# A gated-delta kernel: diagonal blocks copied by ScalarE, masked once by VectorE, and a new order of all engines

### Which function is being tuned?

```python
mixed = lax.conv_general_dilated(mixed, conv_w, ...)   # 4 taps, causal, per channel
mixed = jax.nn.silu(mixed)
...
def step(state, ts):
    q_t, k_t, v_t, g_t, b_t = ts
    state = state * g_t
    kv_mem = einsum('bhk,bhkv->bhv', k_t, state)
    delta = b_t * (v_t - kv_mem)
    state = state + einsum('bhk,bhv->bhkv', k_t, delta)
    o_t = einsum('bhk,bhkv->bhv', q_t, state)
    return (state, o_t)
...
core = core * rsqrt(mean(core * core) + EPS) * (1 + norm_w) * silu(z)
out = einsum('bsv,hv->bsh', core, W_out)
```

### What was edited?

`dve_inv0` made four masked products, each on one quarter of the partitions, from `a_t` into `blk_t`. Now ScalarE copies the four 32-column blocks (`act_blk`, new), and VectorE multiplies all of `blk_t` by the mask in place, once. A semaphore `blk_copied` is between them. The convolution is unchanged. The orders of the pieces in all five step functions are changed; the pieces themselves are as they were.

```diff
@@ -391,7 +391,7 @@
         kg_ready kk_ready qk_ready qkm_ready gm_ready d_ready decay_ready at_ready
         attn_ready gate2_ready inv_ready ks_ready qs_ready r_ready tr_ready u_ready ktu_ready
         s_ready oq_ready au_ready o_ready oss_ready gate3_ready state_zero wo_ready nw_ready rr_ready ot_ready
-        g_ready op_ready acc_done zeroed gsplit_step""".split()
+        g_ready op_ready acc_done zeroed gsplit_step blk_copied""".split()
     s = {n: sem(n) for n in names}
     m16s, later = junk[:, 0:B32], junk[:, B32:B32 + 1]
     for n in ("inv_pe", "inv_dv", "inv_act", "inv_pw"):
@@ -763,10 +763,8 @@
 
     def dve_inv0(dve, it):
 
-        wait(dve, s["at_ready"], it, GC, GC)
-        for rows in quarter:
-            last = dve.tensor_tensor(blk_t[rows, :, :], a_t[rows, :, rows], every(m16)[rows], ALU.mult)
-        last.then_inc(s["inv_dv"], 1)
+        wait(dve, s["blk_copied"], it, 1, 1)
+        dve.tensor_tensor(blk_t[:, :, :], blk_t[:, :, :], every(m16), ALU.mult).then_inc(s["inv_dv"], 1)
 
     def dve_blk(dve, it):
         dv(dve, it, 1)
@@ -814,6 +812,13 @@
         for rows in (quarter[1], quarter[3]):
             last = dve.tensor_scalar(left[rows, :, 0:B32], p32[rows], -1.0, None, ALU.mult)
         last.then_inc(s["inv_dv"], 1)
+
+    def act_blk(act, it):
+        wait(act, s["at_ready"], it, GC, GC)
+        wait(act, s["inv_dv"], back(it, 1), NDV, 9)
+        for rows in quarter:
+            last = act.activation(blk_t[rows, :, :], a_t[rows, :, rows], ACT.Copy)
+        last.then_inc(s["blk_copied"], 1)
 
     def act_pw1(act, it):
         wait(act, s["inv_dv"], it, NDV, 4)
...
     def pe_step(pe, i1, i2, i3, i4):
...
+        if i1:
+            pe_project(pe, i1, 1)
+        if i3:
+            pe_qs(pe, i3, 2)
             pe_tr(pe, i3, 2, 0)
             pe_tr(pe, i3, 2, 1)
-            pe_qs(pe, i3, 2)
+        if i2:
+            pe_inv(pe, i2, 1)
+        if i1:
+            pe_project(pe, i1, 2)
+        if i2:
+            pe_inv(pe, i2, 2)
+        if i4:
+            pe_out(pe, i4, 1, i2)
+        if i2:
+            pe_inv(pe, i2, 3)
+        if i1:
+            pe_project(pe, i1, 3)
+        if i2:
+            pe_inv(pe, i2, 4)
+        if i3:
             pe_ktu(pe, i3, 2, 0)
-        if i2:
-            pe_inv(pe, i2, 4)
-        if i3:
+            pe_au(pe, i3, 2)
             pe_ktu(pe, i3, 2, 1)
-            pe_au(pe, i3, 2)
         if i2:
             pe_inv(pe, i2, 5)
         if i3:
+            pe_z(pe, i3, 0, i1)
             pe_ks(pe, i3, 3, 0)
             pe_ks(pe, i3, 3, 1)
         if i2:
             pe_inv(pe, i2, 6)
-        if i3:
+            pe_inv(pe, i2, 7)
+        if i3:
+            pe_qs(pe, i3, 3)
             pe_tr(pe, i3, 3, 0)
             pe_tr(pe, i3, 3, 1)
-            pe_qs(pe, i3, 3)
-        if i2:
-            pe_inv(pe, i2, 7)
+        if i2:
+            pe_inv(pe, i2, 8)
         if i3:
             pe_ktu(pe, i3, 3, 0)
             pe_ktu(pe, i3, 3, 1)
             pe_au(pe, i3, 3)
         if i2:
-            pe_inv(pe, i2, 8)
+            pe_inv(pe, i2, 9)
         if i3:
             pe_z(pe, i3, 1, i1)
         if i2:
-            pe_inv(pe, i2, 9)
-        if i4:
-            pe_out(pe, i4, 1, i2)
-        if i2:
             pe_inv(pe, i2, 10)
...
     def dve_step(dve, i1, i2, i3, i4):
...
```

More of the change, by code:

```diff
@@ L1064, in sp_step @@
     def sp_step(sp, i1, i2, i3, i4):
+        if i4:
+            sp_wout(sp, i4)
         if i1:
@@ L1068, in sp_step @@
             sp_zweights(sp, i3)
-        if i4:
-            sp_wout(sp, i4)
     def pe_step(pe, i1, i2, i3, i4):
@@ L1075, in pe_step @@
             pe_decay(pe, i2, 1)
-            pe_ktrans(pe, i2)
         if i4:
@@ L1079, in pe_step @@
         if i2:
-            pe_qtrans(pe, i2)
+            pe_ktrans(pe, i2)
         if i3:
@@ L1084, in pe_step @@
             pe_qs(pe, i3, 0)
+        if i2:
+            pe_qtrans(pe, i2)
+        if i3:
             pe_tr(pe, i3, 0, 0)
@@ L1091, in pe_step @@
             pe_ktu(pe, i3, 0, 1)
-            pe_au(pe, i3, 0)
-            pe_ks(pe, i3, 1, 0)
         if i2:
@@ L1096, in pe_step @@
         if i3:
+            pe_ks(pe, i3, 1, 0)
             pe_ks(pe, i3, 1, 1)
@@ L1101, in pe_step @@
             pe_tr(pe, i3, 1, 0)
-            pe_qs(pe, i3, 1)
             pe_tr(pe, i3, 1, 1)
@@ L1105, in pe_step @@
             pe_vtrans(pe, i2, 1)
+            pe_qk(pe, i2)
+        if i3:
+            pe_au(pe, i3, 0)
+        if i2:
+            pe_kk(pe, i2)
         if i3:
             pe_ktu(pe, i3, 1, 0)
-        if i2:
[L1109 to L1112, removed]
+            pe_qs(pe, i3, 1)
+            pe_ktu(pe, i3, 1, 1)
         if i4:
@@ L1115, in pe_step @@
         if i3:
-            pe_ktu(pe, i3, 1, 1)
+            pe_au(pe, i3, 1)
+            pe_ks(pe, i3, 2, 0)
+            pe_ks(pe, i3, 2, 1)
         if i1:
-            pe_project(pe, i1, 2)
+            pe_project(pe, i1, 1)
         if i3:
-            pe_ks(pe, i3, 2, 0)
-            pe_au(pe, i3, 1)
+            pe_qs(pe, i3, 2)
+            pe_tr(pe, i3, 2, 0)
+            pe_tr(pe, i3, 2, 1)
         if i2:
@@ L1124, in pe_step @@
         if i1:
-            pe_project(pe, i1, 3)
+            pe_project(pe, i1, 2)
         if i2:
             pe_inv(pe, i2, 2)
-        if i3:
-            pe_ks(pe, i3, 2, 1)
-            pe_z(pe, i3, 0, i1)
+        if i4:
+            pe_out(pe, i4, 1, i2)
         if i2:
             pe_inv(pe, i2, 3)
-        if i3:
-            pe_tr(pe, i3, 2, 0)
-            pe_tr(pe, i3, 2, 1)
-            pe_qs(pe, i3, 2)
-            pe_ktu(pe, i3, 2, 0)
+        if i1:
+            pe_project(pe, i1, 3)
         if i2:
@@ L1140, in pe_step @@
         if i3:
+            pe_ktu(pe, i3, 2, 0)
+            pe_au(pe, i3, 2)
             pe_ktu(pe, i3, 2, 1)
-            pe_au(pe, i3, 2)
         if i2:
@@ L1164, in pe_step @@
         if i2:
-            pe_inv(pe, i2, 9)
-        if i4:
-            pe_out(pe, i4, 1, i2)
-        if i2:
             pe_inv(pe, i2, 10)
     def act_step(act, i1, i2, i3, i4):
-        if i1:
-            act_wsplit(act, i1, 0)
         if i2:
@@ L1176, in act_step @@
         if i1:
+            act_wsplit(act, i1, 0)
             act_wsplit(act, i1, 1)
@@ L1179, in act_step @@
             act_decay(act, i2, 1)
+            act_ksquares(act, i2)
         if i3:
-            act_zsplit(act, i3, 0)
-            act_zsplit(act, i3, 1)
-        if i2:
[L1184 to L1188, removed]
             act_u(act, i3, 0, 0)
@@ L1193, in act_step @@
             act_qsquares(act, i2)
-        if i3:
-            act_u(act, i3, 1, 0)
         if i1:
-            act_wsplit(act, i1, 3)
             act_raw(act, i1, 0)
         if i3:
+            act_oq(act, i3, 0)
+            act_u(act, i3, 1, 0)
             act_u(act, i3, 1, 1)
@@ L1202, in act_step @@
         if i1:
+            act_wsplit(act, i1, 2)
+            act_wsplit(act, i1, 3)
+        if i3:
+            act_zsplit(act, i3, 0)
+        if i2:
+            act_blk(act, i2)
+        if i1:
             act_raw(act, i1, 1)
-            act_raw(act, i1, 2)
+        if i3:
+            act_u(act, i3, 2, 0)
         if i2:
             act_pw1(act, i2)
+        if i3:
+            act_oq(act, i3, 2)
+            act_zsplit(act, i3, 1)
+        if i2:
+            act_pw2(act, i2)
+        if i1:
+            act_raw(act, i1, 2)
+        if i3:
+            act_u(act, i3, 2, 1)
         if i1:
@@ L1210, in act_step @@
             act_osquares(act, i3, 0)
-        if i2:
-            act_pw2(act, i2)
+            act_osquares(act, i3, 1)
+            act_osquares(act, i3, 2)
+            act_ztanh(act, i3, 0)
         if i1:
             act_tanh(act, i1, 0)
[L1215 to L1221, removed]
             act_tanh(act, i1, 1)
         if i3:
-            act_osquares(act, i3, 2)
+            act_oq(act, i3, 3)
             act_u(act, i3, 3, 0)
             act_u(act, i3, 3, 1)
-            act_oq(act, i3, 3)
         if i2:
@@ L1231, in act_step @@
             act_osquares(act, i3, 3)
-            act_ztanh(act, i3, 1)
         if i2:
@@ L1236, in act_step @@
             act_tanh(act, i1, 2)
+        if i3:
+            act_ztanh(act, i3, 1)
+        if i1:
             act_tanh(act, i1, 3)
@@ L1247, in dve_step @@
             dve_resid(dve, i3, 0, 1)
[L1248 to L1251, removed]
         if i4:
@@ L1254, in dve_step @@
         if i1:
-            dve_wsplit(dve, i1, 2)
+            dve_wsplit(dve, i1, 1)
         if i3:
@@ L1258, in dve_step @@
             dve_state(dve, i3, 0, 1)
-            dve_o(dve, i3, 0)
             dve_resid(dve, i3, 1, 0)
@@ L1267, in dve_step @@
             dve_v(dve, i2, 1)
+            dve_qkm(dve, i2)
         if i3:
-            dve_state(dve, i3, 1, 0)
-        if i1:
-            dve_wsplit(dve, i1, 3)
+            dve_o(dve, i3, 0)
         if i2:
-            dve_qkm(dve, i2)
```

(63 more changed lines are left out.)

### Where does the old version spend its time?

How to read it: one execution, slowest core, us unless ns; L and a number is a source line. 1 busy time by engine, 2 the same in 40 slices (tenths; PEclk the granted TensorE clock), 3 DMA queues, 4 the chain that set the end, 5 groups by cost and what they waited for, 6 DMA issues and landing times. The chain is left out here.

```text
span 3133.2 us, 107579 instructions
## 1 busy us (share of the span) xinstructions
PE 2781.2 (89%) x43962; PEld 2255.5 (72%) x43962; DVE 2387.5 (76%) x4885; ACT 1398.5 (45%) x4111; POOL 1918.3 (61%) x2484
## 2 busy tenths in 40 slices
PE   3689999999999999999999999999999999439993
PEld 2577777777777777777777777777777777328872
DVE  3588888998998899898999898888899886411112
ACT  2355555555555555555555555455555554101110
POOL 2667677777777777776777777677777773330003
PEclk9699999999999999999999999999999999569997
DMA  2000000000000000000000000000000000222222
GB/s 104 15 3 6 12 6 12 6 12 6 13 6 13 6 13 6 13 6 13 6 13 6 13 6 13 6 13 6 13 6 13 6 6 3 81 79 88 87 87 89
DMA packets 44107, 70.93 MB, mean 23 GB/s; under 512 B 3952, under 2 KB 32752, under 8 KB 42992
## 3 DMA queue, kind: packets, MB, share of 16 engines
q1 hardware_dynamic: 35312, 50.59, 5.0%
q0 software_dynamic: 3072, 8.39, 0.8%
q10 hardware_dynamic: 5248, 5.24, 0.5%
HBM read 47.44 MB, written 16.78 MB: 20 GB/s over the span
## 5 line engine op out<-in xcount | busy, mean ns | idle before, releaser
L550 DVE SCALAR_TENSOR_TENSOR v_s<-raw,conv_w,v_s 128x512 f32<-128x512 f32 x256 | 318.1, 1262 | 2.4
L490 ACT ACTIVATE raw<-bank 128x512 f32<-128x512 f32 x256 | 152.5, 596 | 371.7 <-PE bank L460 371.7
L950 ACT ACTIVATE u_sb<-bank,k_g 128x128 f32<-128x128 f32 x512 | 167.5, 367 | 279.5 <-PE bank L943 279.1
L587 POOL TENSOR_TENSOR g_m<-upto,g_hl 128x1024 fp32r<-128x1024 f32 x128 | 266.7, 2104 | 2.5 <-POOL g_hl L581 0.4
L664 POOL TENSOR_SCALAR k_d<-k_n,gate 128x128 f32<-128x128 f32 x512 | 263.0, 531 | 0.0
L1053 PE MATMUL bank<-gated,wo_sb 128*128 128x512 f32 x512 | 247.0, 605 | 0.9 <-issue 0.9
L460 PE MATMUL bank<-x_hi,w_hi 128*128 128x512 f32 x512 | 226.4, 442 | 10.7 <-DVE w_lo L440 7.2
L768 DVE TENSOR_TENSOR blk_t<-a_t,m 32x256 f32<-32x256 f32 x256 | 223.5, 873 | 4.7
L985 DVE SCALAR_TENSOR_TENSOR state<-state,gate,bank 128x128 f32<-128x128 f32 x512 | 164.6, 332 | 79.3 <-PE bank L969 79.3
L1808 POOL DMA_INDIRECT y_g<-expert_rows,get_u x32 | 30.3, 947 | 310.1 <-DMA expert_rows<-y_sb 300.6
L935 DVE SCALAR_TENSOR_TENSOR resid<-bank,gate,v_n 128x128 f32<-128x128 f32 x512 | 159.8, 342 | 72.2 <-issue 38.4
(11 more groups left out here) (263 smaller groups left out, 8306.5 us busy)
## 6 DMA issues: line engine op xcount, KB each, us to landing
w_sb<-w SPq DMA_DIRECT2D x16, 1024.0 KB, 9.1
w_sb<-w_heads SPq DMA_DIRECT2D x16, 512.0 KB, 4.2
slot_rows<-oacc SPq DMA_DIRECT2D x5, 1024.0 KB, 8.0
d_sb<-slot_rows SPq DMA_DIRECT2D x8, 640.0 KB, 10.8
expert_rows<-y_sb ACTq DMA_DIRECT2D x8, 640.0 KB, 9.2
w_sb<-w_heads SPq DMA_DIRECT2D x16, 256.0 KB, 3.0
wo_sb<-w_out SPq DMA_DIRECT2D x16, 256.0 KB, 2.6
x_all<-x SPq DMA_DIRECT2D x4, 512.0 KB, 5.2
```

The lines of the kernel that those rows point to most:

```text
L550: dve.scalar_tensor_tensor(out=conv_out(it, j), in0=raw[:, j, k:k + GT], scalar=conv_w[:, j, k:k + 1], in1=conv_out(it, j), op0=ALU.mult, ...
L587: pool.tensor_tensor(g_m[:, n, :, :], upto[:, :].unsqueeze(1).to_broadcast([P, NU, T]), g_hl[:, n, g_of(it) * NU:(g_of(it) + 1) * NU].unsq ...
L950: act.activation(u_sb[:, r, :], scan_cols(r, 1), ACT.Copy, scale=k_g[:, ring(it, 2), c, r:r + 1]).then_inc(s["u_ready"], 1)
```

### How long did it take before?

| | before |
|---|---|
| median of three runs | 3131.8 us |
| profiled execution, own time | 3134.93 us |
| its span in the trace | 3133.2 us |
| TensorE busy, whole span | 2781.2 us, 89% |
| VectorE busy | 2387.5 us, 76% |
| ScalarE busy | 1398.5 us, 45% |
| GpSimd busy | 1918.3 us, 61% |
| mean granted TensorE clock | 0.961 |

### Faster or slower?

Faster: a run takes 3.8% less time than it did.

The changed kernel takes 3012.36 us (median of four, 3011.18 to 3014.06), beside 3132.03 us for the kernel before in the same comparison: 119.7 us less, a ratio of 0.9621 with a 95% interval of 0.9604 to 0.9638. The range of 3005 to 3145 us holds it, near its lower end; the gain was forecast at 59 us and is twice that.

The account below looks back on a forecast made before the run. TensorE and VectorE were both taken as near their limit, TensorE waiting mostly for VectorE. Terms 0.5 + 0.27 + 0.5 - 0.35 = 0.92 us a step, times 64 is 59 us: 3131.8 - 59 = 3073 us, range 3005 to 3145.

Parts of the forecast that it names:

- The block term: Block products ahead of TensorE's inverse: 0.5 us a step from the first stage's wait, 0.5 from VectorE's other savings.
- the first inverse stage's wait: TensorE's first inverse stage waits 1.04 us a step for the blocks; half, 0.5 us, was taken as gone.
- VectorE's other savings: Of VectorE's other 2.1 us a step, a quarter, 0.5 us, was to reach the end through shorter hand-overs.
- room for the copies: ScalarE, busy only 626 of 1200 us, was to gain four copies, about 1.7 us a step.
- The order term: Decay products' wait for the accumulation goes, 0.27 us a step gained; inverse stages 6 and 7 back to back, 0.35 charged.
- The way to slower: Two block hand-overs, ScalarE's strict order and exposed stages 6 to 9: net 0.4 us more a step, 3157 us; slower 0.22.

### Why was the prediction wrong?

**What bounds the kernel.** Forecast were 59 us less, measured 119.7. The prediction called TensorE and VectorE both nearly full, with TensorE waiting for VectorE. This held. The main cause of the 119.7 us is that VectorE had been holding TensorE up in every step of the pipeline, and both halves of the change cut its time: from 35.65 to 30.31 us a step of 39.68 and 37.85. The block change alone, in the old orders, takes 57.4 us off; the new orders alone 42.1; the remaining 20 come only with both. For the block half the cause is shown: with one product in place of four and no copies, three quarters of the diagonal blocks being left out, the old kernel gained 63.4 us, and with the three left-out products done after all, at the end of the step where nothing reads their result, it gained only 11.6, so it was VectorE's time and not the wait for the blocks. For the orders VectorE's shorter time is measured, but only about 15 of their 42 us are tied to it by a run.

**The block term.** It was priced at 0.5 us a step from the first inverse stage's wait and 0.5 from VectorE's other savings, 64 us over 64 steps. Measured in the old orders 57 us, in the new ones 79 (3091.15 to 3012.36). The size was right, but in part by luck: half of the first stage's wait of 1.04 us was expected to stay, and all of it went, in either order, while of the rest of VectorE's saving, also priced at 0.5, little came through in the old orders, where TensorE's idle time fell by 0.86 us in all. VectorE was to lose 2.6 us a step and lost 2.0 in the old orders and 1.5 in the new. Its share of the steady part was forecast at about 84 per cent (the forecast's own numbers give 83); with the block change alone it was 86.8, in the changed kernel 80. The product was charged at 0.88 us and took 0.46 in the changed kernel: the 0.88 us of the four products before was itself lengthened by GpSimd (0.50 us each in the new orders, the same instruction).

**ScalarE.** That it has room for the copies was right. They took 0.41 us each, and copies and hand-over together cost 5.9 us in the old orders.

**The order term: the step that failed.** The prediction counted the new orders at 0.27 us a step gained (TensorE's decay products no longer wait for VectorE's accumulation) and 0.35 lost (inverse stages 6 and 7 stand back to back, with a VectorE addition between them), so at nothing, 5 us to the bad. They gain 42.1 us alone and 63.5 on top of the block change, 0.66 to 0.99 us a step. Both named waits went the way that was told: the first is gone, the second is there at 0.53 us. What was missed is of two kinds. First, VectorE's instructions were costed at the durations of the old trace, as if these were theirs. They depended on what GpSimd ran beside them: the v convolutions took 1.30 us beside the `g_m` products and take 0.75 without, the q convolutions 1.18 and 0.74, the k convolutions went the other way, 0.80 to 1.38. The orders alone cut VectorE by 3.8 us a step without removing an instruction. Second, only TensorE's visible idle time was counted as something to gain. The orders leave it at 2.0 us a step and shorten TensorE's busy time instead, 37.74 to 37.06 us with the same products, so busy time held something that an order can take out. The largest falls are in the scan's products that read VectorE's state and residual: the two groups' busy times add up to 5.93 us a step before and 5.03 with the orders alone, and the block change alone left them at 5.96. Our reading is that short waits between products lie hidden in it, one product being still in flight while the next waits; no run shows it by itself. The Trainium skill, in "Perfetto Trace Analysis" under "Identifying the Most-Contended Engine", says that matmul busy time is no good measure of how close a kernel is to roofline because matmuls are pipelined, and names the busy time of the weight loads as one of two better ones. The traces here agree: from the kernel before to the orders alone the matmuls' idle time stays at 1.9 to 2.0 us a step, while the weight loads' falls from (1200 - 929.69) / 30.24 = 8.9 us to 8.5, and to 7.3 in the changed kernel.

**How much of the order's gain is sharing.** With three quarters of the `g_m` products cut in the old orders the v convolutions fell to 0.92 us and 15.3 us came off, and nothing came off in the changed kernel. So about 15 us is what keeping the `g_m` products off the convolutions is worth in the old orders, out of the 42 us that the orders gain. The rest was not isolated: the kernel before with only its step's end rearranged took 3562.4 us, and the changed kernel with GpSimd's old order 3323.0 us, since a moved piece left another engine waiting in its strict order. Which hand-overs make up the rest stays open.

**Why both together give more.** In the old orders the block change freed VectorE of 2.0 us a step and TensorE's idle time fell by 0.86 us; k convolutions and k SiLU got slower by about 0.4 us each, and the wait for the accumulation grew from 0.27 to 0.41 us. In the new orders, where the convolutions keep their durations, it freed 1.5 us and the idle time fell by 1.10 us, 1.98 to 0.88. That the old order gives part of it back this way fits the rows; it was not tested by itself.

**The way to slower** that the prediction named, ScalarE's strict order holding copies, evictions and u behind one another, did not open: the copies and their hand-over cost 5.9 us in the old orders.

### What carries over to other kernels?

Before an engine's saving is priced, its instructions should be compared with the same instructions elsewhere in the trace: one of 1.30 us whose twin of the same shape takes 0.80 has a neighbour, and an order that parts them saves time that no idle row shows. A saving on a nearly full engine is worth what lies between its meetings with the other one: 1.6 us a step freed just ahead of a wait for TensorE gave 0.24, while 1.24 us put back just ahead of TensorE's next needs cost 0.81. And orders of several engines that were found together have to be judged together: one part of the new order put alone into the old kernel lost 428 us against the kernel before, and one engine's old order put back into the new one lost 190.

### What did the runs show of the hardware?

The same VectorE product of 32 partitions by 256 (fp32, both inputs in SBUF) took 0.88 us on average beside GpSimd's tap work, 0.50 in the new orders, beside its `k_d` products and the first tap, and 0.41 at the end of the old step, with GpSimd idle. In the new orders the 128x512 convolution took 0.74 us with GpSimd idle, and 1.70 and 1.73 us where it began just behind a GpSimd addition over two SBUF tiles (1.29 us) and ran beside it. GpSimd's own times moved as well: `k_d` from 532 to 407 ns, with the same instructions. The Trainium skill, in "SBUF — State Buffer" under "SBUF: two separate sides", says that VectorE and GpSimd share a pair of SBUF ports as a lock held for a whole instruction, which also a VectorE operation with two SBUF inputs needs against a GpSimd operation that reads SBUF. The lengthened instructions here are of this kind, while VectorE's residual, with one input in PSUM, took the same 0.34 us in both kernels; no run here tells a lock from another way of sharing.

TensorE's clock was granted in full, 1.00, in the steady windows of before and after, with TensorE idle up to 2 us a step. In the kernel before with the rearranged end, where its visible idle time is (1200 - 1074.44) / 25.9 = 4.8 us a step, the granted clock was 0.88, a mix of the 2.4 and 1.2 GHz levels: it was 0.50, the lower level, from 1060 to 1070 us, behind 1050 to 1060 us with TensorE busy for 7.0 us, and 1.00 in other stretches. In the changed kernel with GpSimd's old order, at 4.1 us, it was 0.96. The lost hand-overs are paid a second time there: the decay products took 641 ns on average in place of 431.
